# A layer's third gather: six of every 32 table rows are picked by TensorE from an on-chip copy, 26 are gathered by GpSimd

### What is the reference?

```python
def _forward(x, edge_index, W_gat, att_src, att_dst, b_gat, ln_gamma, ln_beta, W1, b1, W2, b2):
    x_flat = x.reshape(M, Dc)
    h = (x_flat @ W_gat).reshape(M, HEADS, NUM_EXPERTS)          # 4 heads x 4 experts
    a_src = (h * att_src).sum(-1)
    a_dst = (h * att_dst).sum(-1)
    e = jax.nn.leaky_relu(a_src[src] + a_dst[dst], negative_slope=0.2)
    e_max = jax.ops.segment_max(e, dst, num_segments=M)
    ee = jnp.exp(e - e_max[dst])
    denom = jax.ops.segment_sum(ee, dst, num_segments=M)
    alpha = ee / (denom[dst] + 1e-16)
    msg = h[src] * alpha[:, :, None]                             # the third gather: h[src]
    agg = jax.ops.segment_sum(msg, dst, num_segments=M).reshape(M, HEADS * NUM_EXPERTS) + b_gat
    scores = _layernorm(agg, ln_gamma, ln_beta).reshape(M, HEADS, NUM_EXPERTS).mean(1)
    ...
    for ei in range(NUM_EXPERTS):
        g = jnp.where(topk_i == ei, w, 0.0).sum(-1)
        hh = jax.nn.gelu(x @ W1[ei] + b1[ei], approximate=False)
        out = out + g[..., None] * (hh @ W2[ei] + b2[ei])
```

```python
def _L0_ffn_ref(x, attention_mask, wr, br, w1, b1, w2, b2):      # the first ffn
    weights = (jnp.einsum('bsd,do->bso', x, wr) + br)[..., 0]
    _, idx = jax.lax.top_k(weights, k)                           # half of the rows are kept
    ...
    h = jax.nn.gelu(jnp.einsum('bkd,dh->bkh', sel, w1) + b1)
    y = jnp.einsum('bkh,hd->bkd', h, w2) + b2
    y = y * w_sel[..., None]
    return processed + x
```

### Which lines change?

Six of the 32 columns of each step are no longer gathered. The closing stage lists their row numbers: the low 8 bits go through a transpose and a small HBM buffer (`picked`), the rest stays on the chip (`chunk`). In the routing stage SyncE spreads the low bits over all partitions, VectorE compares them with the partition's number into a one-hot (`make`), TensorE multiplies that with a copy of the table kept on the chip (`tbl`, two matmuls of 400 columns for each picked column), and VectorE masks one of 25 blocks and sums over them (`take`); the four a_src of these columns are computed in `score`. The picks are placed between the expert ffn's `down` products, and the transposes of the next turn are spread over those of the last expert. `step` is split into `score` and `total`. In the first ffn 20 gated outputs, which stood in one row, become 5 and then one for each of 15 later outputs, and ScalarE's square root of a turn stands ahead of that slot's Gelus.

```diff
             def finish_output(i, j):
                 output(i, j)
                 gate_output(i, j)
+                if i < KNOWN + 3:
+                    gate_early(1)
 
...
-            for n in range(KNOWN * SUPER):
-                gate_output(n // SUPER, n % SUPER)
+            early = iter(range(KNOWN * SUPER))
+
+            def gate_early(count):
+                for n in islice(early, count):
+                    gate_output(n // SUPER, n % SUPER)
+
+            gate_early(5)
...
-            def norm(i):
+            def root(i):
                 now = slice(i * SUPER, (i + 1) * SUPER)
                 act.wait_ge(var_ready, i + 1)
                 act.activation(std[:, now], std[:, now], ACT.Sqrt).then_inc(std_ready, 1)
+
+            def norm(i):
...
+            root(0)
             norm(0)
             copies(0)
             act.wait_ge(got, 64)
             for i in range(1, turns):
+                root(i)
                 go(SLOT // 2)
                 norm(i)
                 go(SLOT - SLOT // 2)
...
+BYPE = 6
+BYPOOL = BC2 - BYPE
...
+    HALF = BYPE // 2
+    BLKS = NB // 2
+    SELS = 3 * BYPE
...
+    rep = spare[:, 0:BYPE * P]
+    hot = [s.sb(f"hot{k}", [P, 2, HALF * P]) for k in range(2)]
+    blk = spare[:, BYPE * P:BYPE * (P + BLKS)].rearrange("p (c a) -> p c a", a=BLKS)
+    tbl = s.sb("tbl", [P, 2, BLKS * F])
+    kept = g.dstf[:, 0:BLKS * F].rearrange("p (a f) -> p a f", f=F)
+    dots = spare[:, BYPE * (P + BLKS):BYPE * (P + BLKS + F)].rearrange("p (c f) -> p c f", f=F)
...
-                for c in range(BC2):
+                for c in range(BYPOOL):
                     col = t * BC2 + c
                     pool.indirect_dma_start(ge[k][:, c, :], None, table,
                                             bass.IndirectOffsetOnAxis(ap=src[:, col:col + 1], axis=0)).then_inc(got[k], 16)
             for k in range(3):
-                pool.wait_ge(got[k], 16 * BC2 * ((steps - k + 2) // 3))
+                pool.wait_ge(got[k], 16 * BYPOOL * ((steps - k + 2) // 3))
...
+            def spread(i, t0):
+                t = i * 3 + t0
+                sp.wait_ge(rep_used, i * 3 + t0)
+                sp.dma_start(rep, picked[bass.ds(t * (BYPE * P), BYPE * P)].partition_broadcast(P)).then_inc(rep_got, 16)
+
+            def turn(i):
+                spread(i, 2)
+                store_outputs(i, 0)
+                store(i, 0)
+                spread(i, 3)
+                store_outputs(i, 1)
+                store(i, 1)
+                spread(i, 4)
+                store_outputs(i, 2)
+                store_outputs(i, 3)
+                store(i, 2)
...
-            def add_bias(i, q):
-                v.wait_ge(y_stored[q % 2], (i * 2 + (q // 2 + 1)) * 16)
-                for j in range(SUPER):
-                    n = q * SUPER + j
-                    v.wait_ge(out_ready, i * YU + (10 + n + 1))
-                    v.tensor_tensor(yb[q % 2][:, j, :], py[n % 2][:, 0:D], b2[:, q, :], ALU.add).then_inc(out_read, 1)
-
-            def step(i, t0):
+            def add_bias(i, q, j):
+                n = q * SUPER + j
+                if j == 0:
+                    v.wait_ge(y_stored[q % 2], (i * 2 + (q // 2 + 1)) * 16)
+                v.wait_ge(out_ready, i * YU + (10 + n + 1))
+                v.tensor_tensor(yb[q % 2][:, j, :], py[n % 2][:, 0:D], b2[:, q, :], ALU.add).then_inc(out_read, 1)
+
+            def make(i, t0, z):
+
+                v.wait_ge(rep_got, i * 48 + (t0 + 1) * 16)
+                for k in range(2):
+                    ln.mark(v.tensor_scalar(hot[z][:, k, :], rep[:, z * HALF * P:(z + 1) * HALF * P], g.nodeid[:, k:k + 1], None,
+                                            ALU.is_equal))
+                if z:
+                    cols = chunk[:, bass.ds((i * 3 + t0) * BYPE, BYPE)]
+                    ln.mark(v.tensor_tensor(blk, cols.rearrange("p (c o) -> p c o", o=1).to_broadcast([P, BYPE, BLKS]),
+                                            g.chunkno[:, 0:BLKS].rearrange("p (o a) -> p o a", o=1)
+                                            .to_broadcast([P, BYPE, BLKS]), ALU.is_equal))
+                ln.settle()
+                v.sem_inc(hot_ready, 1)
+                if z:
+                    v.sem_inc(rep_used, 1)
+
+            def take(m, k, c):
+
+                v.wait_ge(selected, m + 1)
+                ln.link(v.tensor_tensor(kept, pt[c % 2][:, 0:BLKS * F].rearrange("p (a f) -> p a f", f=F),
+                                        blk[:, c, :].rearrange("p (a o) -> p a o", o=1).to_broadcast([P, BLKS, F]), ALU.mult))
+                v.sem_inc(sel_read, 1)
+                ln.link(v.tensor_reduce(ge[k][:, BYPOOL + c, 0:F], kept.rearrange("p a f -> p f a"), AX.X, ALU.add))
+
+            def select(i, n):
+
+                t0, c = 1 + n // BYPE, n % BYPE
+                take(i * SELS + (BYPE + n), t0 % 3, c)
+                if c % HALF == HALF - 1:
+                    make(i, t0 + 1, c // HALF)
+
+            def score(i, t0):
                 t, k = i * 3 + t0, t0
                 last_k = (t0 + 2) % 3
                 cs = bass.ds(t * BC2, BC2)
-                v.wait_ge(got[k], (i + 1) * (16 * BC2))
+                h = ge[k][:, BYPOOL:BC2, 0:F]
+                ln.link(v.tensor_tensor(dots, h, att[:, 0, :].rearrange("p (o f) -> p o f", o=1)
+                                        .to_broadcast([P, BYPE, F]), ALU.mult))
+                ln.link(v.tensor_reduce(ge[k][:, BYPOOL:BC2, F:T], dots.rearrange("p c (h e) -> p c h e", h=GH), AX.X, ALU.add))
+                v.wait_ge(got[k], (i + 1) * (16 * BYPOOL))
...
+            def total(i, t0):
+                t, k = i * 3 + t0, t0
+                last_k = (t0 + 2) % 3
...
             def turn(i, more):
+                score(i, 0)
                 if more:
                     v.wait_ge(turned, i * SUPER + SUPER)
                     norm(i + 1)
-                for q in range(EXPERTS):
-                    add_bias(i, q)
-                    if q < 3:
-                        step(i, q)
+                for j in range(SUPER):
+                    add_bias(i, 0, j)
+                    select(i, j)
+                total(i, 0)
+                add_bias(i, 1, 0)
+                select(i, 5)
+                score(i, 1)
+                for j in range(1, SUPER):
+                    add_bias(i, 1, j)
+                    select(i, SUPER + j)
+                total(i, 1)
+                for j in range(2):
+                    add_bias(i, 2, j)
+                    select(i, 2 * SUPER + j)
+                score(i, 2)
+                for j in range(2, SUPER):
+                    add_bias(i, 2, j)
+                    select(i, 2 * SUPER + j)
+                for j in range(SUPER):
+                    add_bias(i, 3, j)
+                    if j >= 2:
+                        select(i, 3 * SUPER + j - 2)
+                total(i, 2)
 
             ln.mark(v.memset(mb[2][:], 0.0))
-            ln.link(v.memset(ob[2][:, BC2 - 1, :], 0.0))
+            ln.mark(v.memset(ob[2][:, BC2 - 1, :], 0.0))
+            for k in range(2):
+                ln.mark(v.tensor_copy(tbl[:, k, :].rearrange("p (a f) -> p a f", f=F),
+                                      own[:].rearrange("p (a k) w -> p k a w", k=2)[:, k, :, 0:F]))
+            ln.settle()
             norm(0)
+            make(0, 0, 0)
+            make(0, 0, 1)
+            for c in range(BYPE):
+                take(c, 0, c)
+                if c % HALF == HALF - 1:
+                    make(0, 1, c // HALF)
             with v.Fori(0, turns - 1) as i:
-                ln.enter(i, 3 * (6 + 3 * GH))
+                ln.enter(i, 3 * (8 + 3 * GH) + 2 * SELS + 3 * 5)
                 turn(i, True)
                 ln.leave(turns - 1)
             turn(turns - 1, False)
-            step(turns, 0)
-            step(turns, 1)
+            score(turns, 0)
+            for c in range(BYPE):
+                take(SELS * turns + BYPE + c, 1, c)
+            total(turns, 0)
+            score(turns, 1)
+            total(turns, 1)
             v.wait_ge(done, steps + 3)
...
+            def down(i, q, j):
+                n = q * SUPER + j
+                if j == 0:
+                    pe.wait_ge(acted, i * HU + ((q + 1) * uses + 4))
+                pe.wait_ge(out_read, i * YU + (n + 1))
+                for c in range(HC):
+                    ins = pe.matmul(py[n % 2][:, 0:D], ht[q % 2][:, c, j * P:(j + 1) * P], w2[:, q * HC + c, :],
+                                    start=(c == 0), stop=(c == HC - 1))
+                ins.then_inc(out_ready, 1)
+
+            def pick(i, t0, c, m):
+
+                if c % HALF == 0:
+                    pe.wait_ge(hot_ready, i * 6 + (2 * t0 + 1 + c // HALF))
+                for k in range(2):
+                    ins = pe.matmul(pt[c % 2][:, 0:BLKS * F], hot[c // HALF][:, k, c % HALF * P:(c % HALF + 1) * P], tbl[:, k, :],
+                                    start=(k == 0), stop=(k == 1))
```

(145 more changed lines are left out.)

### Where does the old version spend its time?

The page is one execution under the profiler, slowest core; times in us unless marked ns, Lnnn a source line. Parts: engine busy times, 40 slices in busy tenths (PEclk is TensorE's granted clock), DMA queues, the critical chain, the costliest instruction groups (busy, mean ns, idle before and its releaser), DMA issues. The chain is left out here.

```text
span 4871.3 us, 44329 instructions
## 1 busy us (share of the span) xinstructions
PE 2289.5 (47%) x8646; PEld 1689.1 (35%) x8646; DVE 2993.5 (61%) x9135; ACT 1862.3 (38%) x5930; POOL 3003.5 (62%) x3012
## 2 busy tenths in 40 slices
PE   0521211211178978555555555264666666666200
PEld 0311111111056753344444444153444444444100
DVE  8568878887555867688988889662222222222228
ACT  2134444343355231477777777351222222222000
POOL 3477777777430043677777777345777777777740
PEclk9955555555579988555555555567888887788555
DMA  2278888888639012566666666301221211221116
GB/s 95 72 266 315 304 307 297 321 295 315 223 88 420 1 41 92 179 221 214 221 223 219 217 215 212 114 14 39 41 41 41 41 41 41 41 41 41 30 52 225
DMA packets 247295, 756.94 MB, mean 155 GB/s; under 512 B 71603, under 2 KB 139373, under 8 KB 217389
## 3 DMA queue, kind: packets, MB, share of 16 engines
q1 hardware_dynamic: 116396, 506.24, 27.2%
q0 software_dynamic: 121776, 239.79, 18.4%
q10 hardware_dynamic: 8912, 8.79, 0.6%
HBM read 469.25 MB, written 285.37 MB: 155 GB/s over the span
## 5 line engine op out<-in xcount | busy, mean ns | idle before, releaser
L2281 POOL DMA_INDIRECT x1l_ge<-rtable,x1e_src x1024 | 980.0, 957 | 328.1 <-issue 311.5
L1984 POOL DMA_INDIRECT g1e_kv<-kvtable,g_src x782 | 826.0, 1056 | 242.9 <-issue 235.8
L1091 POOL DMA_INDIRECT g0e_zg<-ztable,g_src x782 | 789.6, 1010 | 243.5 <-issue 237.9
L2056 ACT ACTIVATE g1e_kv<-g1e_kv 128x32 f32<-128x32 f32 x3128 | 690.4, 316 | 0.0
L2010 PE MATMUL g1e_pe<-g_wedge,g1e_eat 64*128 64x128 f32 x1564 | 414.8, 439 | 448.1 <-DVE g1e_kv L2093 426.1
L2010 PEld LDWEIGHTS g1e_pe<-g_wedge,g1e_eat 64*128 64x128 f32 x1564 | 350.2, 324 | 532.4 <-issue 523.9
L2416 PE MATMUL x1l_ph<-x1l_xt,x1r_w 128*128 128x320 f32 x1280 | 379.8, 456 | 234.1 <-ACT l_room L2460 233.5
L1200 PE MATMUL g0e_pt<-g0e_dg,g0e_xn 128*128 128x128 f32 x200 | 60.4, 458 | 752.3 <-ACT g0e_dg L1229 722.9
L1180 DVE SCALAR_TENSOR_TENSOR g0e_ob<-g0e_ob,g0e_wd,g0e_zg 128x256 f32<-128x256 f32 x782 | 381.8, 488 | 42.3 <-ACT g0e_zg L1260 15.8
L2426 PE MATMUL x1l_py<-x1r_w,l_room 128*128 128x256 f32 x1600 | 367.7, 391 | 25.8 <-DVE x1l_yb L2332 25.8
L2416 PEld LDWEIGHTS x1l_ph<-x1l_xt,x1r_w 128*128 128x128 f32 x1280 | 256.0, 202 | 349.9 <-ACT l_room L2460 243.7
(11 more groups left out here) (453 smaller groups left out, 4882.5 us busy)
## 6 DMA issues: line engine op xcount, KB each, us to landing
gat_sums<-g0e_ob SPq DMA_DIRECT2D x46, 2193.0 KB, 8.4
g0e_ea<-in_edge_attr SPq DMA_DIRECT2D x46, 2176.0 KB
msg_sums<-g1e_ob SPq DMA_DIRECT2D x46, 1156.0 KB, 4.5
qfirst<-f_zero SPq DMA_DIRECT2D x46, 1088.0 KB, 27.2
g1e_qd<-qfirst SPq DMA_DIRECT2D x46, 1088.0 KB, 5.4
expert_outputs<-x1l_yb SPq DMA_DIRECT2D x40, 640.0 KB, 3.0
x1g_y<-expert_outputs SPq DMA_DIRECT2D x10, 2560.0 KB, 9.6
g1e_ea<-in_edge_attr SPq DMA_DIRECT2D x46, 544.0 KB, 6.9
```

Source lines behind the costliest of these rows:

```text
L1091: pool.indirect_dma_start(zg[h][:, k, :], None, ztable, bass.IndirectOffsetOnAxis(ap=g.src[:, col:col + 1], axis=0)).then_inc(z_got[h], 16)
L1984: pool.indirect_dma_start(kv[t % KV][:, k, 0:2 * MSG], None, kvtable, bass.IndirectOffsetOnAxis(ap=g.src[:, col:col + 1], axis=0)).then_in ...
L2056: ins = act.activation(vv, vv, ACT.Copy, scale=kv[t % KV][:, k, 2 * MSG + a:2 * MSG + a + 1])
L2281: pool.indirect_dma_start(ge[k][:, c, :], None, table, bass.IndirectOffsetOnAxis(ap=src[:, col:col + 1], axis=0)).then_inc(got[k], 16)
```

### What were the times without the change?

| | |
|---|---|
| time before, median of 3 runs | 4,868.69 us (4,866.66 to 4,882.04) |
| profiled execution, its own time | 4,873.01 us |
| profiled execution, span | 4,871.3 us |
| mean granted TensorE clock, of full speed | 0.666 |
| TensorE matmul busy | 2,289.5 us, 47% |
| VectorE busy | 2,993.5 us, 61% |
| ScalarE busy | 1,862.3 us, 38% |
| GpSimd busy | 3,003.5 us, 62% |
| third gather, 1,024 indirect DMAs | 980.0 us busy, 957 ns each |

### Faster or slower?

Faster: a run takes 5.5% less time than it did.

The kernel took 4,602.4 us after the change (median, 4,599.9 to 4,604.1) against 4,869.6 us before (here the median of four executions): ratio 0.9446, 95% interval 0.9429 to 0.9464, 267 us less. The forecast was 4,695 us, in a range from 4,640 to 4,765: the direction was right, the size was far too small.

A forecast was written before the change was run, and what follows sets the result against it. GpSimd's gathers bound the routing stage before, TensorE after, at about 104 us a turn instead of 120: stage minus 175 us, preparation plus about 5, first ffn minus about 6, giving 4,695 us, range 4,640 to 4,765.

The forecast's parts named there:

- the queue sets the time before the change: Third gather: GpSimd's queue issues back to back, 1.25 us a gather, 96 gathers or 120 us a turn.
- 192 x 1.25 = 240 us leave it: Third gather: the change leaves 78 gathers a turn, 97.5 us; in all 240 us leave GpSimd's queue.
- TensorE would become the limit at 104 us a turn: Routing stage: TensorE's work plus bubbles make a turn about 104 us instead of 120.
- 98 of work: TensorE in a routing turn: 70 us of existing records, about 3 of transposes, 24.5 of picks.
- 6 of waits: TensorE's bubbles in a routing turn (exponential with table loads, scores, copies), estimated at 6 us.
- a stage of 1,107 us: Routing stage: 10 turns and two steps at 33 us, 1,107 us instead of 1,282, minus 175.
- VectorE would need about 62 us a turn: Routing stage: VectorE's 32 us a turn plus 24 for takes and some 6 for masks and scores; not the limit.
- its main risk that it stays at 0.81: Routing stage: granted clock stays 0.81, TensorE needs 121 us a turn, kernel about 4,885 us; slower given 0.03.
- priced at 24.5 us at full clock: Routing stage: eighteen picks add 36 TensorE calls of 400 columns, 72 records, 24.5 us a turn.
- the first ffn gives about 6 us: First ffn: spread gates and early roots give back about 6 us.
- the list of picks and the first one-hots cost 5 us: End of the closing stage and first one-hots: preparing the picks adds about 5 us.

### Why the prediction had the direction right and the size wrong

The main cause of the outcome is that GpSimd's gather queue set the routing stage before the change and still sets it after it, with fewer gathers in it. 1,024 gathers took 1,290.8 us from the first to the last, 832 took 1,057.6 us: 192 gathers less at 1.26 us are 242 us, and the 832 left grew by 0.011 us each, 9 us together, which gives the 233 measured. With the routing change alone, the first ffn left as it was, the kernel took 4,634 us against 4,867 (ratio 0.9522), 233 us less. The first ffn's two small edits alone gave about 27 us (ratio 0.9944, interval 0.9927 to 0.9960). The forecast was 175 us for the one and 6 us for the other. A turn in what follows is one of the ten of the expert ffn, with three steps and, after the change, 78 gathers.

- The prediction said that the queue sets the time before the change, back to back at 1.25 us a gather, and that 192 x 1.25 = 240 us leave it: right. After the change it ran at 1.268 us a gather, and waited for VectorE 0.6 us in 600.
- It said that TensorE would become the limit at 104 us a turn, 98 of work and 6 of waits, for a stage of 1,107 us: wrong, and the largest miss. The gathers still set the average, 78 x 1.268 = 98.9 us a turn, and the stage took 1,058 us, 49 us less than forecast. With half of each pick's product left out (12 us of TensorE a turn at full clock) the time did not move (ratio to before 0.9444 against 0.9446), so TensorE was not the limit. Its own limit was near all the same: with two more columns of each step not gathered it became the limit, and a turn took 97.0 us, 95.0 of work and 2.0 of waits. So the work was priced 3 us too high, and the 6 us of waits, an estimate that was read from no row, were three times the 2 us that are there. Of the 20 us in 600 that TensorE waits after the change, 13.6 stay in that kernel; the others were slack that the gathers leave.
- It said that VectorE would need about 62 us a turn and be no limit: right, 131 us in 200, 65 a turn. What VectorE does for one pick (`take`) costs 0.57 + 0.83 = 1.40 us, where 1.32 was scaled from the bias addition.
- It let the granted clock rise to full, and named as its main risk that it stays at 0.81: it rose to 0.99, as the picks filled waits between TensorE's products (131.5 us busy in 200 before, 193 after). In the kernel with half of each pick it was busy 175 us of 200 at 0.93. This is in line with the Trainium skill, "TensorE: Matmul & The Clock Gate", Part 1, by which the default state is throttled and activity releases the throttle. The higher clock pays a small part of the picks: TensorE was busy 75.6 us a turn before and 95.8 after, 20 more, where the picks were priced at 24.5 us at full clock.
- It said that the first ffn gives about 6 us: wrong by a factor of four to six. It gave 27 us at the end and 37 in the trace. The term was read from the waits of TensorE (14 us) and ScalarE (16 us) for VectorE; the wait that carried most of it stood on VectorE: 51.6 us for ScalarE's square root, which stood behind two Gelus that waited for TensorE, which waited for VectorE. With the root in front alone, VectorE's wait fell to 17.6 us and the kernel took 23 us less (ratio 0.9953, 0.9938 to 0.9968). TensorE's granted clock in that stretch was 0.84 and became 0.96; how much of the gain is the clock and how much the shorter waits was not separated. Spreading 15 of the gated outputs alone moved nothing at the end (ratio 1.0003).
- It said that the list of picks and the first one-hots cost 5 us: not seen. From the end of the first ffn to the first gather it took 1,529.7 us after and 1,532.8 before. In the trace with the routing change alone, list included, it was 1,533.1, in that with the first ffn's edits alone 1,528.3, so a cost of this size is no larger than the spread.

Summed on the traces: 49 to 58 us of the miss lie in the routing stage (49 against the stage's forecast length, 58 against its forecast gain, as the stage before was 1,290.8 us long and not 1,282), 31 in the first ffn, 8 in the preparation. The range was too narrow on the fast side, since both large terms were set as if each added cost ended on the path. That the clock would rise was a guess between two values and came out; the gathers' share, 240 us, would have been the better forecast of the stage by itself.

What stays open: the traces give the first ffn's parts 37 us, the timed ratio 27 (19 to 36), and the two halves of the change add up to some 10 us less than the whole, which is no more than the intervals allow.

### What carries over to other kernels?

When work moves from a saturated queue to engines with slack, price both limits and take the larger one; waits that an engine has while it isn't the limit are no measure of those it keeps when it is. A quick test of the limit is to take away half of one engine's added work: if nothing moves, it isn't that engine. How near that engine's own limit lies shows only when the other one is relieved: here 97.0 us a turn against 98.9. Where three engines wait for one another in a ring, add up the waits on each of them and not only on the busiest one, and try to move the small instruction that closes the ring (here one 0.2 us square root for each of ten turns) ahead of the long ones.

### What did the runs show of the hardware?

More work on TensorE ran at a higher granted clock without the stage getting longer: 131.5 us busy in 200 at 0.81 before, 193 at 0.99 after, 175 at 0.93 with half of each pick's product left out.

Gathers are slowed by some of VectorE's instructions and not by others. In one stretch of the kernel after (start, duration, engine, operation, number of instructions):

```profile
3705.65 0.94 POOL L2308 DMA_INDIRECT x1l_ge<-rtable,x1e_src  x1 [0.30 <-issue]
3705.69 0.57 DVE L2396 TENSOR_TENSOR g_dstf<-x1l_pt,x1e_keep 128x400 f32<-128x400 f32 x1 [0.92 <-PE x1l_pt L2545]
...
3711.90 0.94 POOL L2308 DMA_INDIRECT x1l_ge<-rtable,x1e_src  x1 [0.30 <-issue]
3711.94 0.82 DVE L2439 TENSOR_TENSOR_SCAN x1l_ob<-x1l_wd,x1l_ob 128x32 f32<-128x32 f32 x4
...
3712.67 0.87 DVE L2443 TENSOR_TENSOR x1l_ge<-x1l_ge,x1l_wd 128x128 f32<-128x128 f32 x4
...
3713.15 1.21 POOL L2308 DMA_INDIRECT x1l_ge<-rtable,x1e_src  x1 [0.30 <-issue]
3713.58 3.40 DVE L2447 TENSOR_TENSOR_SCAN x1l_ob<-x1l_wd,x1l_ob,x1l_ge 128x32 f32<-128x32 f32 x16
...
3714.66 1.07 POOL L2308 DMA_INDIRECT x1l_ge<-rtable,x1e_src  x1 [0.30 <-issue]
```

A gather took 0.94 us beside a take's product and beside the first four scans, 1.21 and 1.07 us beside the weighting products and the sixteen scans behind them. The whole trace says the same, with each gather put to the VectorE line that it overlaps longest: 287 gathers beside the takes took 0.94 us on average, as the 117 beside an idle VectorE did, 21 beside the first four scans 0.95, 88 beside the sixteen scans 1.08 and 15 beside the weighting products 1.21. The Trainium skill, "GPSIMD Engine Reference", section 8 (Key points), says that GpSimd shares its SBUF interfaces with VectorE and contends with its instructions in a 2-port mode or with two SBUF inputs. The trace agrees in part. The takes' product has one of its inputs in PSUM and slowed nothing, and most of the slow gathers stand beside instructions whose inputs all lie in SBUF; but the first four scans have all their inputs in SBUF too, and their gathers were hardly slower. What sets them apart no run here shows. The takes are about two thirds of what VectorE gained, and they cost the gathers nothing, which is how VectorE could go from 54 to 131 us busy in 200 while a gather grew by only about 1%.
